# Statistics of two interleaved graphs in one bn_stats, and the top-2 steps in another order: a GNN layer and a routed FFN on one core

## The chip, the cores and the metric

The kernel runs on 1 core of one Trainium2 chip. The metric is device time in microseconds for one launch, the median of several runs. The engines are TensorE (PE, with its weight loads as PEld), VectorE (DVE), ScalarE (ACT), GpSimd (POOL) and SyncE (SP), which starts the large loads.

## The reference

128 graphs of 128 nodes with 128 channels each, float32, and one 128x128 adjacency matrix per graph. Both layers begin with a layer norm without parameters.

```
x = x + gnn(layernorm(x), adj)     # h = LN(x; gamma, beta); relu((adj @ h) @ W_rel + b_rel + h @ W_root) + input
x = x + ffn(layernorm(x))          # scores = x @ Wg + bg over 8 experts; top-2 mask, not weighted
                                   # per chosen expert: gelu(x @ W1 + b1) @ W2 + b2, summed over the two
```

So each of the 16384 tokens needs two sets of mean and variance: one of its row of the input x (the second layer norm of the GNN is worked out from the same figures), and one of its row x1, the output of the GNN layer.

## The kernel before

There are two stages. **The graph stage** works in 32 units of UB = 4 graphs. A unit's data is [128 partitions = nodes, 4 graphs, 128 channels]. Each engine has its own program, written out by hand as slots: slot n handles several units at different depths (`back(k, q, d, 8)` is the unit d slots ago). Eight slots form a body: `slots(0)` is written out, then a hardware loop runs the body for k = 1, 2, 3, then a tail. So each engine jumps backward twice, after k = 1 and after k = 2. Semaphores tie the engines together.

In slot n VectorE does the following for these units, in this order: statistics of x for unit n (`stats1`, four bn_stats of 128 channels each), `mark` of a routing pair in even slots, `last_residual` of unit n-2, `x1` of unit n-3 (it needs TensorE's `conv` of that unit), `rstds2` of unit n-4, `aggregate1` of unit n (four bn_aggr), `variances1` of unit n, `stats2` of unit n-3 (four bn_stats on x1), `ranks_of_own` in even slots (needs TensorE's `ranks`), `aggregate2` of unit n-3 (four bn_aggr, which write mean and variance into the row that is scattered later), `positions` in even slots, `variances2`, `rstds1` of unit n (needs ScalarE's square root of `variances1`), `coefs` of unit n. In odd slots the 13 steps of `top2` for a pair of units (eight graphs) are dealt out between these; each depends on the one before.

TensorE in slot n: `conv` of unit n-2, `x1_transposes` of unit n-3 (needs `x1`), `ranks` or `counts`, `z_transposes`, `gates`, `products`, `adj_transposes`. ScalarE's slot holds `stds2`, `normed`, the copies out of PSUM, `stds1` and `residual`.

GpSimd scatters each unit's rows to a table in HBM ordered by expert pair: `scatter` copies the token ids (L461), waits for `s_pos`, which `positions` raises once per two units, and issues four indirect DMAs (L468). It starts with some work on the expert weights (L446 to L451).

**The chunk stage** begins when all scatters have landed: SyncE waits for them (L416), loads sorted rows chunk by chunk, and TensorE runs the experts (L1162 to L1192). There VectorE's loop body covers 12 chunks and is run 7 times.

Counted with its waits, register arithmetic and branches, VectorE's compiled loop body has 398 instructions in the graph stage and 293 in the chunk stage.

Of the kernel before, what the change touches and what calls it, by code (L numbers as in the profile page):

```python
# [154 lines left out]
def build(nc, x, adj, W_rel, b_rel, W_root, gamma, beta, Wg, bg, W1, b1, W2, b2, table, ids, pad, out):  # L155
    rows_dram = nc.dram_tensor("rows_by_group", [NG * REGION, ROW], F32, kind="Internal").ap()

    with ExitStack() as ctx:
# [43 lines left out]
        st1 = sb("st1", [P, 2, UB, 6])  # L202
        mv1 = sb("mv1", [P, 2, UB, 2])
# [6 lines left out]
        st2 = sb("st2", [P, 2, UB, 6])  # L210
# [426 lines left out]
        def _(dve):  # L637
# [52 lines left out]
            def stats1(k, q, b):  # L690
                m = q % LOADS
                if b == 0:
                    dve.wait_ge(s_x[m], 16 * (A_DEEP // LOADS * k + q // LOADS + 1))
                last = dve.bn_stats(st1[:, q % 2, b], xin[:, m, b])  # L694
                if b == UB - 1:
                    last.then_inc(s_bn1, 1)

            def aggregate1(k, q):
                dve.wait_ge(s_bn1, 2 * (A_DEEP * k + q) + 1)
                dve.sem_inc(s_turn_dve, 1)  # L700
                for b in range(UB):
                    last = dve.bn_aggr(mv1[:, q % 2, b], st1[:, q % 2, b])
                last.then_inc(s_bn1, 1)

            def variances1(k, q):
                n, t = A_DEEP * k + q, q % 2
                dve.wait_ge(s_bn1, 2 * n + 2)
                dve.tensor_scalar(var1[:, t, 0], mv1[:, t, :, 1], EPS, None, ALU.add)

                dve.tensor_scalar(var1[:, t, 1], mv1[:, t, :, 1], 1.0 + EPS, EPS * EPS, ALU.mult, ALU.add)\  # L710
                    .then_inc(s_var1, 1)
# [5 lines left out]
            def coefs(k, q):  # L717

                n, m = A_DEEP * k + q, q % 4
                dve.wait_ge(s_rstd1, n + 1)  # L720
                dve.tensor_scalar(xr_scale[:, m], rstd1[:, m, 0], 1.0, None, ALU.add)
                dve.scalar_tensor_tensor(bias[:, m], mv1[:, q % 2, None, :, 0].to_broadcast([P, 2, UB]), -1.0,  # L722
# [9 lines left out]
            def stats2(k, q, b):  # L732
                if b == 0:
                    dve.wait_ge(s_x1, A_DEEP * k + q + 1)
                last = dve.bn_stats(st2[:, q % 2, b], row[:, q, b, 0:P])
                if b == UB - 1:
                    last.then_inc(s_bn2, 1)

            def aggregate2_wait(k, q):
                dve.wait_ge(s_bn2, 2 * (A_DEEP * k + q) + 1)  # L740
                dve.sem_inc(s_turn_dve, 1)

            def aggregate2(k, q, b):
                last = dve.bn_aggr(row[:, q, b, MEAN:VAR + 1], st2[:, q % 2, b])
                if b == UB - 1:
# [487 lines left out]
```

## Time and profile before

| | |
|---|---|
| median of 3 runs | 537.04 us (536.29 to 541.75) |
| profiled execution, span | 532.8 us |
| PE busy | 472.9 us, 89% |
| PEld busy | 463.3 us, 87% |
| DVE busy | 377.9 us, 71% |
| ACT busy | 386.1 us, 72% |
| POOL busy | 304.1 us, 57% |
| mean granted clock of TensorE | 0.952 |

The span runs from the first to the last instruction of one profiled execution; what lies around it is not in the span. Busy shares are averages over both stages. Times in the profile count from the start of the span.

### The profile page before, as it was taken

What the parts mean: (1) busy time and instruction counts of PE and PEld (TensorE: products, weight loads), DVE (VectorE), ACT (ScalarE), POOL (GpSimd) and SP (SyncE); (2) the same over time, 40 slices, a digit from 0 to 9 for tenths busy, and PEclk for the clock granted to TensorE, in tenths of its full rate; (3) what the DMA queues carried; (4) which work ended last, traced back from release to release, by engine and by line L of the source; (5) the groups of instructions that cost most, each with busy time, mean ns of one, the idle gap of its engine ahead of it and who ended that gap; (6) DMA issues with size and microseconds to landing.
All of it is one profiled execution on the core that took longest, in us unless ns stands there. A gap on an engine that the chain in (4) does not pass through costs nothing.

```text
span 532.8 us, 16373 instructions
## 1 busy us (share of the span) xinstructions
PE 472.9 (89%) x4119; PEld 463.3 (87%) x4119; DVE 377.9 (71%) x1881; ACT 386.1 (72%) x1006; POOL 304.1 (57%) x332
## 2 busy tenths in 40 slices
PE   1799999899989999402999999999999999999993
PEld 1789999899989998301999999999999999999993
DVE  3599999779879997733566767767676766777661
ACT  2588888768878887101778787887878787878781
POOL 0372766765766777662365656565655656565654
PEclk9999999979999999555899999999999999999998
DMA  8678445424443431112122222222222221222200
GB/s 241 166 234 257 128 132 160 128 84 149 131 126 120 128 122 47 41 46 79 49 75 66 73 64 79 65 76 66 78 69 77 72 77 58 73 59 67 74 26 27
DMA packets 66664, 51.82 MB, mean 97 GB/s; under 512 B 10348, under 2 KB 62326, under 8 KB 66624
## 3 DMA queue, kind: packets, MB, share of 16 engines
q1 hardware_dynamic: 56560, 34.12, 22.6%
q0 software_dynamic: 9056, 17.07, 9.5%
q10 hardware_dynamic: 1008, 0.21, 0.2%
q14 instruction: 28, 0.23, 0.2%
q8 instruction: 12, 0.20, 0.2%
HBM read 30.53 MB, written 22.59 MB: 100 GB/s over the span
## 4 chain that ended last, share of the span: by engine, by line
PE 69%; issue 9%; POOL 9%; DVE 7%; DMA 2%; ACT 1%; POOLq 1%; ACTq 1%; DVEq 0%; SPq 0%
PE bank L1192 26%; PE bank L1180 17%; POOL rows_by_group L468 8%; PE bank L1175 5%; PE bank L1162 3%; PE bank L1061 3%; PE bank L1074 3%; PE bank L1079 3%; PE bank L1098 2%; PE bank L1089 2%; PE bank L1048 2%; PE bank L1039 1%; DMA bgb<-in_L_ffn_bg 1%; DVE st L694 1%; DVE row L687 1%
## 5 line engine op out<-in xcount | busy, mean ns | idle before, releaser
L483 POOL DMA_INDIRECT out_rows<-ob,out_ids x155 | 158.0, 1020 | 127.1 <-DVE ob L1012 79.9
L613 ACT ACTIVATE gT<-bank,wbuf 128x256 f32<-128x256 f32 (+1 forms) x368 | 132.2, 442 | 53.5 <-PE bank L1180 36.1
L468 POOL DMA_INDIRECT rows_by_group<-row,pos x128 | 123.8, 967 | 76.2 <-issue 31.6
L1192 PE MATMUL bank<-wbuf,gT 128*128 128x128 f32 x1240 | 153.3, 275 | 0.8 <-ACT gT L613 0.8
L1192 PEld LDWEIGHTS bank<-wbuf,gT 128*128 128x128 f32 x1240 | 145.9, 192 | 1.0 <-ACT gT L613 1.0
L1180 PE MATMUL bank<-xsT,w1buf 128*128 128x256 f32 x756 | 106.8, 290 | 0.1
L1180 PEld LDWEIGHTS bank<-xsT,w1buf 128*128 128x128 f32 x756 | 95.4, 192 | 0.5 <-issue 0.5
L1010 DVE COPY out_ids<-row_ids 128x2 uint32<-128x2 uint32 (+1 forms) x92 | 16.2, 176 | 86.0 <-PE bank L1192 86.0
L980 DVE TENSOR_SCALAR xs<-rows 128x128 f32<-128x128 f32 x155 | 47.7, 346 | 14.2 <-DMA rows<-rows_by_group 14.2
L525 ACT ACTIVATE z<-xin,bias,rstd 128x128 f32<-128x128 f32 x128 | 52.3, 481 | 0.5 <-DVE bias L722 0.5
L593 ACT ACTIVATE w1buf<-w_hl 128x512 fp32r x63 | 40.6, 644 | 15.1 <-DMA chunk_tab<-chunk_cols 14.4
L1162 PE MATMUL bank<-tab,xs 128*128 128x128 f32 x155 | 32.8, 279 | 19.6 <-DVE xs L980 19.6
L594 ACT ACTIVATE wbuf<-experts 128x258 f32 (+1 forms) x92 | 45.8, 498 | 0.0
L549 ACT ACTIVATE xr<-xin,bias,xr_scale 128x128 f32<-128x128 f32 x96 | 40.1, 485 | 0.0
L1162 PEld LDWEIGHTS bank<-tab,xs 128*128 128x128 f32 x155 | 20.2, 144 | 20.3 <-DVE xs L980 20.3
L603 ACT ACTIVATE xsT<-bank 128x256 fp32r<-128x256 f32 x63 | 24.6, 390 | 16.8 <-PE bank L1162 16.8
L1061 PEld LDWEIGHTS bank<-w_gam,zT 128*128 128x128 f32 x256 | 35.3, 200 | 1.0
L1061 PE MATMUL bank<-w_gam,zT 128*128 128x128 f32 x256 | 35.4, 283 | 0.0
L1074 PEld LDWEIGHTS bank<-w_gam,zT 128*128 128x128 f32 x256 | 33.9, 193 | 1.3
L1098 PEld LDWEIGHTS bank<-wg,x1T 128*128 128x128 f32 x256 | 32.1, 197 | 3.2 <-ACT x1T L541 2.3
L1098 PE MATMUL bank<-wg,x1T 128*128 128x8 f32 x256 | 33.7, 258 | 1.2 <-ACT x1T L541 1.2
L1012 DVE TENSOR_TENSOR ob<-bank,xb 128x256 f32<-128x256 f32 (+1 forms) x92 | 34.4, 373 | 0.0
(141 smaller groups left out, 849.0 us busy)
## 6 DMA issues: line engine op xcount, KB each, us to landing
rows<-rows_by_group SPq DMA_DIRECT2D x63, 132.0 KB
xin<-in_x SPq DMA_DIRECT2D x32, 256.0 KB, 3.0
ain<-in_adj SPq DMA_DIRECT2D x32, 256.0 KB
rows_by_group<-pad_rows SPq DMA_DIRECT2D x4, 924.0 KB, 5.5
out_rows<-ob,out_ids POOLq DMA_INDIRECT x155
rows_by_group<-row,pos POOLq DMA_INDIRECT x128, 2.6
rows<-rows_by_group SPq DMA_DIRECT2D x29, 66.0 KB
experts<-in_L_ffn_W SPq DMA_DIRECT2D x1, 1024.0 KB, 7.8
```

The lines of the kernel that those rows point to most:

```text
L468: pool.indirect_dma_start(rows_dram, bass.IndirectOffsetOnAxis(ap=pos[:, q // 2, g:g + 1], axis=0), row[:, q, b], None).then_inc(s_scat[q] ...
L483: pool.indirect_dma_start(out, bass.IndirectOffsetOnAxis(ap=out_ids[:, m, j:j + 1], axis=0), ob[:, m, j], None, bounds_check=TOKENS - 1, o ...
L525: last = act.activation(z[:, t, b], xin[:, q % LOADS, b], ACT.Identity, bias=bias[:, q % 4, 1, b:b + 1], scale=rstd1[:, q % 4, 1, b:b + 1])
L594: act.activation(wbuf[:, m, 1, skip:PACK], experts[:, bass.ds(e, 1), skip:PACK].rearrange("p o c -> p (o c)"), ACT.Copy)\
L613: last = act.activation(gT[:, t, s, h, 0:size], ps_h[t][s][:, h, 0:size], ACT.Gelu, bias=wbuf[:, m, s, PACK - HT + h:PACK - HT + h + 1])
L980: last = dve.tensor_scalar(xs[:, t, j], rows[:, m, j, 0:P], rows[:, m, j, MEAN:MEAN + 1], rows[:, m, j, RSTD:RSTD + 1], ALU.subtract, ALU. ...
L1061: last = pe.matmul(ps_p[:, b], zT[:, t, b], w_gam[:, 0], start=False, stop=b == UB - 1, skip_group_check=True)
L1074: pe.matmul(ps_c[t][:, b], zT[:, t, b], w_gam[:, 1], start=False, stop=False, skip_group_check=True)
L1098: last = pe.matmul(ps_g[:, UB * t + b], x1T[:, t, b], wg[:, :], start=True, stop=True)
L1162: last = pe.transpose(ps_xs[t][:, j * P:(j + 1) * P], xs[:, t, j], ident)
L1180: last = pe.matmul(ps_h[t][s][:, h], w1buf[:, m, s, w, h * P:(h + 1) * P], xsT[:, t, v], start=w + v == 0, stop=w == 1)
L1192: last = pe.matmul(ps_y[t][:, j], gT[:, t, s, h, j * P:(j + 1) * P], wbuf[:, m, s, HID + h * P:HID + (h + 1) * P], start=s + h == 0, stop= ...
```

## The change

One bn_stats per two graphs takes the place of one per graph. It reads the two graphs interleaved (channel by channel, graph b and graph b+1 in turn, a step of 512 bytes between neighbours), so that the even elements are one graph and the odd ones the other. Its six outputs are count, mean and summed squared deviation of the even elements and of the odd ones, so they are both graphs' statistics and no bn_aggr follows. The variance is the third figure divided by 128, which goes into the multiply of `variances1` and `variances2`. A new tensor_copy, `means2`, writes mean and the third figure of x1 into the row; nothing reads the second of these later. The two stand-alone increments of `s_turn_dve` go, too. `last_residual` moves behind `x1` and `rstds2`. The 13 top-2 steps are dealt out between fewer instructions, and the last two come after `coefs`.

```diff
--- before.py
+++ after.py
@@ -199,15 +199,14 @@
         xin = sb("xin", [P, LOADS, UB, P])
         ain = sb("ain", [P, LOADS, UB, P])
 
-        st1 = sb("st1", [P, 2, UB, 6])
-        mv1 = sb("mv1", [P, 2, UB, 2])
+        st1 = sb("st1", [P, 2, UB, 3])
         var1 = sb("var1", [P, 2, 2, UB])
         std1 = sb("std1", [P, 2, 2, UB])
         rstd1 = sb("rstd1", [P, 4, 2, UB])
         xr_scale = sb("xr_scale", [P, 4, UB])
         bias = sb("bias", [P, 4, 2, UB])
 
-        st2 = sb("st2", [P, 2, UB, 6])
+        st2 = sb("st2", [P, 2, UB, 3])
         var2 = sb("var2", [P, 2, UB])
         std2 = sb("std2", [P, 2, UB])
         z = sb("z", [P, 2, UB, P])
@@ -688,38 +687,37 @@
                     .then_inc(s_x1, 1)
 
             def stats1(k, q, b):
+
                 m = q % LOADS
                 if b == 0:
                     dve.wait_ge(s_x[m], 16 * (A_DEEP // LOADS * k + q // LOADS + 1))
-                last = dve.bn_stats(st1[:, q % 2, b], xin[:, m, b])
-                if b == UB - 1:
+                last = dve.bn_stats(st1[:, q % 2, b:b + 2].rearrange("p b v -> p (b v)"),
+                                    xin[:, m, b:b + 2].rearrange("p b c -> p c b"))
+                if b == UB - 2:
                     last.then_inc(s_bn1, 1)
 
-            def aggregate1(k, q):
-                dve.wait_ge(s_bn1, 2 * (A_DEEP * k + q) + 1)
-                dve.sem_inc(s_turn_dve, 1)
-                for b in range(UB):
-                    last = dve.bn_aggr(mv1[:, q % 2, b], st1[:, q % 2, b])
-                last.then_inc(s_bn1, 1)
-
-            def variances1(k, q):
-                n, t = A_DEEP * k + q, q % 2
-                dve.wait_ge(s_bn1, 2 * n + 2)
-                dve.tensor_scalar(var1[:, t, 0], mv1[:, t, :, 1], EPS, None, ALU.add)
-
-                dve.tensor_scalar(var1[:, t, 1], mv1[:, t, :, 1], 1.0 + EPS, EPS * EPS, ALU.mult, ALU.add)\
+            def variances1(k, q, w):
+                n, t = A_DEEP * k + q, q % 2
+                if w == 0:
+                    dve.wait_ge(s_bn1, n + 1)
+                    dve.tensor_scalar(var1[:, t, 0], st1[:, t, :, 2], 1.0 / P, EPS, ALU.mult, ALU.add)
+                    return
+
+                dve.tensor_scalar(var1[:, t, 1], st1[:, t, :, 2], (1.0 + EPS) / P, EPS * EPS, ALU.mult, ALU.add)\
                     .then_inc(s_var1, 1)
 
             def rstds1(k, q):
                 dve.wait_ge(s_std1, A_DEEP * k + q + 1)
                 dve.reciprocal(rstd1[:, q % 4], std1[:, q % 2]).then_inc(s_rstd1, 1)
 
-            def coefs(k, q):
+            def coefs(k, q, w):
 
                 n, m = A_DEEP * k + q, q % 4
-                dve.wait_ge(s_rstd1, n + 1)
-                dve.tensor_scalar(xr_scale[:, m], rstd1[:, m, 0], 1.0, None, ALU.add)
-                dve.scalar_tensor_tensor(bias[:, m], mv1[:, q % 2, None, :, 0].to_broadcast([P, 2, UB]), -1.0,
+                if w == 0:
+                    dve.wait_ge(s_rstd1, n + 1)
+                    dve.tensor_scalar(xr_scale[:, m], rstd1[:, m, 0], 1.0, None, ALU.add)
+                    return
+                dve.scalar_tensor_tensor(bias[:, m], st1[:, q % 2, None, :, 1].to_broadcast([P, 2, UB]), -1.0,
                                          rstd1[:, m], ALU.mult, ALU.mult).then_inc(s_coef, 1)
 
             def last_residual(k, q):
@@ -732,22 +730,18 @@
             def stats2(k, q, b):
                 if b == 0:
                     dve.wait_ge(s_x1, A_DEEP * k + q + 1)
-                last = dve.bn_stats(st2[:, q % 2, b], row[:, q, b, 0:P])
-                if b == UB - 1:
+                last = dve.bn_stats(st2[:, q % 2, b:b + 2].rearrange("p b v -> p (b v)"),
+                                    row[:, q, b:b + 2, 0:P].rearrange("p b c -> p c b"))
+                if b == UB - 2:
                     last.then_inc(s_bn2, 1)
 
-            def aggregate2_wait(k, q):
-                dve.wait_ge(s_bn2, 2 * (A_DEEP * k + q) + 1)
-                dve.sem_inc(s_turn_dve, 1)
-
-            def aggregate2(k, q, b):
-                last = dve.bn_aggr(row[:, q, b, MEAN:VAR + 1], st2[:, q % 2, b])
-                if b == UB - 1:
-                    last.then_inc(s_bn2, 1)
-
             def variances2(k, q):
-                dve.wait_ge(s_bn2, 2 * (A_DEEP * k + q) + 2)
-                dve.tensor_scalar(var2[:, q % 2], row[:, q, :, VAR], EPS, None, ALU.add).then_inc(s_var2, 1)
+                dve.wait_ge(s_bn2, A_DEEP * k + q + 1)
+                dve.tensor_scalar(var2[:, q % 2], st2[:, q % 2, :, 2], 1.0 / P, EPS, ALU.mult, ALU.add)\
+                    .then_inc(s_var2, 1)
+
+            def means2(k, q):
+                dve.tensor_copy(row[:, q, :, MEAN:VAR + 1], st2[:, q % 2, :, 1:3])
 
             def rstds2(k, q):
                 dve.wait_ge(s_std2, A_DEEP * k + q + 1)
@@ -839,47 +833,45 @@
                     pair = A_DEEP // 2 * k + q // 2 - (2 if q % 2 else 3)
                     choice = top2(pair, (q - 5) % A_DEEP) if choosing else iter(())
                     if unit(k, q):
-                        for b in range(UB):
+                        for b in range(0, UB, 2):
                             stats1(k, q, b)
                     if placing:
                         mark(pair)
-                    if unit(k, q, 2):
-                        last_residual(*back(k, q, 2, A_DEEP))
                     if unit(k, q, 3):
                         x1(*back(k, q, 3, A_DEEP))
                     if unit(k, q, 4):
                         rstds2(*back(k, q, 4, A_DEEP))
                     next(choice, None)
-                    if unit(k, q):
-                        aggregate1(k, q)
+                    if unit(k, q, 2):
+                        last_residual(*back(k, q, 2, A_DEEP))
                     next(choice, None)
                     if unit(k, q):
-                        variances1(k, q)
-                    for b in range(UB):
-                        next(choice, None)
+                        for w in range(2):
+                            variances1(k, q, w)
+                            next(choice, None)
+                    for b in range(0, UB, 2):
                         if unit(k, q, 3):
                             stats2(*back(k, q, 3, A_DEEP), b)
-                    next(choice, None)
+                        next(choice, None)
                     if placing:
                         ranks_of_own(pair)
                     if unit(k, q, 3):
-                        aggregate2_wait(*back(k, q, 3, A_DEEP))
-                    for b in range(UB):
-                        if unit(k, q, 3):
-                            aggregate2(*back(k, q, 3, A_DEEP), b)
-                        next(choice, None)
+                        variances2(*back(k, q, 3, A_DEEP))
+                    next(choice, None)
+                    if unit(k, q, 3):
+                        means2(*back(k, q, 3, A_DEEP))
+                    next(choice, None)
                     if placing:
                         positions(pair, (q // 2 + 1) % 4)
-                    if unit(k, q, 3):
-                        variances2(*back(k, q, 3, A_DEEP))
-                    next(choice, None)
                     if isinstance(k, int) and A_DEEP * k + q == 1:
                         fold_constants()
                     if unit(k, q):
                         rstds1(k, q)
                     next(choice, None)
                     if unit(k, q):
-                        coefs(k, q)
+                        for w in range(2):
+                            coefs(k, q, w)
+                            next(choice, None)
                     for _ in choice:
                         pass
                     if isinstance(k, int) and k + q == 0:
```

## Rows read from the trace of the kernel before

**Rows 1.** The page's second part: TensorE's granted clock in 40 equal slices

```profile
PEclk9999999979999999555899999999999999999998
```

**Rows 2.** Chain that ended last, in order of time: start us, us, what

```profile
27.17 0.69 DVE row L687
...
45.66 0.61 DVE row L687
...
101.28 2.82 issue
...
152.96 2.97 issue
...
242.54 2.27 DMA rows_by_group<-row,pos
```

**Rows 3.** GpSimd in order of time: start us, us, what [idle before <-releaser]

```profile
49.45 1.15 POOL L468 DMA_INDIRECT rows_by_group<-row,pos  x1 [12.74 <-DVE pos L831]
...
110.02 0.98 POOL L468 DMA_INDIRECT rows_by_group<-row,pos  x1 [2.58 <-DVE pos L831]
...
124.06 0.98 POOL L468 DMA_INDIRECT rows_by_group<-row,pos  x1 [3.27 <-DVE pos L831]
...
153.39 0.98 POOL L468 DMA_INDIRECT rows_by_group<-row,pos  x1 [0.84 <-POOL row L461]
...
161.13 0.97 POOL L468 DMA_INDIRECT rows_by_group<-row,pos  x1 [2.77 <-DVE pos L831]
...
242.54 0.96 POOL L468 DMA_INDIRECT rows_by_group<-row,pos  x1 [0.30 <-issue]
```

**Rows 4.** TensorE in order of time around the two stalls, columns as above

```profile
106.36 1.02 PE L1089 MATMUL bank<-tab,row 128*128 128x128 f32 x4 [1.98 <-DVE row L687]
...
115.40 0.60 PE L1089 MATMUL bank<-tab,row 128*128 128x128 f32 x4
...
150.09 0.60 PE L1089 MATMUL bank<-tab,row 128*128 128x128 f32 x4
...
158.12 0.66 PE L1089 MATMUL bank<-tab,row 128*128 128x128 f32 x4 [2.06 <-DVE row L687]
```

**Rows 5.** VectorE in order of time, first instruction after each backward jump

```profile
104.23 0.87 DVE L694 BATCH_NORM_STATS2 st<-xin 128x6 f32<-128x128 f32 x4 [2.83 <-issue]
...
156.05 0.87 DVE L694 BATCH_NORM_STATS2 st<-xin 128x6 f32<-128x128 f32 x4 [3.00 <-issue]
```

**Rows 6.** Busy time (and records) of PE, PEld, DVE, ACT, POOL by window; clock, DMA, GB/s

```profile
104.23:156.05 51.82, 49.84 (x434) 48.48 (x432) 42.40 (x265) 40.85 (x106) 33.19 (x42) 0.93 0.41 126
...
297.00:332.00 35.00, 35.00 (x311) 35.00 (x311) 24.49 (x101) 28.47 (x77) 20.52 (x21) 1.00 0.24 71
```

**Rows 7.** VectorE's waits from 262 to 515: us in total, times, longest us

```profile
DVE out_ids L1010 <- PE bank L1192: 77.5, 87, 1.7
```

**Rows 8.** VectorE's groups to 215 us: xcount | busy us, mean ns | idle before

```profile
L694 DVE BATCH_NORM_STATS2 st<-xin 128x6 f32<-128x128 f32 x128 | 27.7, 278 | 6.3 <-issue 5.8 <-DMA xin<-in_x 0.4
...
L702 DVE BATCH_NORM_AGGREGATE mv<-st 128x2 f32<-128x6 f32 x128 | 11.7, 153 | 0.5 <-DVE st L694 0.3
...
L687 DVE SCALAR_TENSOR_TENSOR row<-bank,xr 128x512 f32<-128x512 f32 x32 | 21.9, 684 | 1.0 <-issue 1.0
```

**Rows 9.** The same view from 215 us: one operation at two widths

```profile
L988 DVE TENSOR_TENSOR xb<-rows,b_pair 128x256 f32<-128x256 f32 x63 | 26.2, 415 | 0.0
...
L988 DVE TENSOR_TENSOR xb<-rows,b_pair 128x128 f32<-128x128 f32 x29 | 8.1, 280 | 0.0
```

**Rows 10.** The start: VectorE and TensorE in order of time, before the first scatter

```profile
33.36 3.23 DVE L708 TENSOR_SCALAR var<-mv 128x4 f32<-128x4 f32 x1
...
40.23 0.66 PE L1089 MATMUL bank<-tab,row 128*128 128x128 f32 x4 [0.42 <-DVE row L687]
...
47.57 0.38 DVE L826 TENSOR_TENSOR rank_m<-bank,onehot 128x224 f32<-128x224 f32 x1
...
48.15 0.36 DVE L831 TENSOR_REDUCE pos<-rank_m 128x8 uint32<-128x224 f32 x1
```

## Prediction, made before the changed kernel ran

> **What bounds the kernel now.** I read the chain of waits first, because the shares of busy time mix two stages. The change touches only VectorE's program in the graph stage, so the question is what sets the end of that stage. The granted clock in 40 slices [rows 1] shows the gap between the stages: it reads 5 in the 17th to 19th slice, after 213 us, where TensorE has run out of graphs and the last rows are still being scattered.
>
> Read backwards, the chain [rows 2] goes from the first load of sorted rows to the landing of a scatter that GpSimd issued at 242.54 us. From there it follows GpSimd's scatters. GpSimd's own order of time [rows 3] says why. Before a unit's first scatter it idles 0.84 us behind its own id copy even when nothing is late (153.39). A unit then takes 5.87 us (124.06 to 153.39 is five units). TensorE has almost the same pace: 115.40 to 150.09 is six units, 5.78 us each [rows 4]. So GpSimd never catches up: any microsecond it waits for positions is a microsecond at the end of the stage. It waited for VectorE's positions once at the start (first scatter at 49.45) and three times later, 2.58, 3.27 and 2.77 us before 110.02, 124.06 and 161.13 [rows 3]. Less 0.84 each, these three cost 1.74 + 2.43 + 1.93 = 6.1 us.
>
> Where do those three come from? VectorE sits idle 2.83 and 3.00 us ahead of its first `stats1` at 104.23 and 156.05, and the view names no releaser but "issue" [rows 5]; the chain has the same two pieces [rows 2]. 51.8 us lie between them, the time of eight slots, and these are the two places where VectorE jumps back to the head of the loop. `x1` comes late, and TensorE waits 1.98 us at 106.36 and 2.06 us at 158.12 for it [rows 4]. After the first gap the clock drops as well: over 51.8 us the granted clock is 0.93 [rows 6], and from 106.36 to the next `x1_transposes` at 115.40 a slot takes 9.04 us instead of 5.78, 3.3 us more [rows 4]. The wait before 124.06 is that loss arriving at GpSimd. The reader should see one cause, two stalled jumps, behind all three waits.
>
> **The change part by part.** *Instructions.* Between the two jumps VectorE shows 265 records [rows 6]. Per unit the change takes out two bn_stats and four bn_aggr for each of the two norms, 12, and adds `means2`: 11 fewer, 88 per body, leaving 177. Two stand-alone semaphore increments per unit go too, so a compiled body of 398 falls to at most 398 - 88 - 16 = 294.
>
> *The jump.* The trace does not say what the stalled jump waits for. It does offer a second loop: in the chunk stage VectorE has 101 records per 35 us [rows 6], a compiled body of 293, and jumps back every 35 us. There its longest wait in 253 us is 1.7 us, all of it put down to TensorE, and no piece is called issue [rows 7]. So a body of 398 stalls 3 us at each of two jumps and one of 293 at none. The new body, at most 294, is at the second one's size. I take the stall as gone. Bounds: nothing gained at the jumps (the stall stays), or all of the 6.1 us of waits, which includes the clock drop, since without the 1.98 us gap TensorE has no idle time there.
>
> The Trainium skill, Runtime: NRT & Kernel Launch, section Instruction fetch mechanics, says that an engine other than TensorE holds 512 instructions in two blocks of 256, and that a jump to one outside those blocks waits for a fetch. By that rule 398 instructions lie in three blocks unless they start early in one, and 294 mostly in two; the time would be the one forecast here. That the trace has one stalling and one smooth loop agrees with it; that it is the block and not something else in the loops, no row shows.
>
> *Cost of the new statistics.* A bn_stats of 128 takes 0.216 us of VectorE's busy time (27.7 over 128), a bn_aggr 0.091 (11.7 over 128) [rows 8]. Doubling the width of a tensor_tensor from 128 to 256 adds 0.135 us [rows 9], so the new one should cost 0.351. Per two units: 16 x 0.216 = 3.5 becomes 8 x 0.351 = 2.8, minus 16 x 0.091 = 1.5 for bn_aggr, plus 2 x 0.1 for `means2`: 2.0 us less. VectorE's load was 42.40 over four pairs, 10.6 [rows 6]; it becomes 8.6 against GpSimd's 11.7. No row has a bn_stats with a step of 512 bytes. Lower bound 0.351; upper bound 0.62, by the 0.684 us of the 128x512 operation [rows 8], as if each element took two turns. At 0.62 the load is 10.8, still under 11.7, so either end lies beside GpSimd's work. I take the lower one.
>
> The Trainium skill, SBUF — State Buffer, section Door 1: The DMA port swizzle, says that reads which leave a 16-byte line at each element pay a penalty. This pattern does so always; at twice the stream that is the upper bound above, and the sum would lose about 1 us at the start.
>
> *Reordering.* In even slots `x1` comes earlier by the 0.25 us of `last_residual`. In odd slots the top-2 chain has less beside it, and its last two steps lie behind `coefs`. VectorE then waits for ScalarE's square root, and finishes the slot about as late as before. With the jumps smooth and GpSimd setting the pace this costs nothing; if the stall stays, it eats the saving at the jump. `last_residual` only frees buffers that ScalarE's `residual` frees later anyway. `means2` stands behind `variances2`, ahead of `positions`, in place of four bn_aggr, some 0.15 us less.
>
> *The start.* Here VectorE is on the path: `x1` holds TensorE 0.42 us at 40.23 [rows 10], and it is a piece of the chain at 27.17 and 45.66 [rows 2], where I put its hold on TensorE at 0.3 us each. From 33.36 to 36.57 a tensor_scalar sits 3.23 us while GpSimd works on the weights [rows 10]; that ends when GpSimd ends, whatever I save before. After it come `stats2` and `stats1` at 0.1 us less each, no bn_aggr (0.38), `last_residual` out of the way (0.25), 0.8 us. I count 1.1 us for TensorE. From `ranks_of_own` at 47.57 to `positions` at 48.15 lie 0.58 us, which become 0.4 [rows 10]. First scatter 1.3 us earlier; bounds 0.3 (slow statistics) and 1.8.
>
> *Sum.* 1.3 + 6.1 = 7.4 us, and the chunk stage follows at once, since its chunk table is made from counts, which end with TensorE's part of the stage and not with the scatters. Span 532.8 - 7.4 = 525.4. The median of the runs lies 4.2 us above the span (537.04 against 532.8), which I carry over: 537.04 - 7.4 = **529.6 us**. GpSimd's unbroken series from 48.1 us is then the bound; the next thing that could be late is TensorE's pace, which is 0.09 us per unit faster.
>
> **The rivals.** *A: the stalls stay.* For it: two loops are little evidence, and both have more than one difference. Then the start gives 1.3 us and the path from jump to `positions` some 0.4 (shorter statistics, no bn_aggr, `x1` ahead of `last_residual`, less the later end of the odd slot): 1.7 us, 535.3. TensorE's gap stays near 1.9 us, and whether the clock falls behind it was different at the two jumps: the 9th slice, after the first, shows 7, the 12th, around the second, 9 [rows 1]. Without a drop it would be up to 3 us less, 532; *B: with one behind both*, the 3.3 us reach GpSimd after the second jump too, about 3.1 of them unabsorbed: 538.4.
>
> *C, the slower side: the interleaved read is dear.* What is free on VectorE per two units is 11.7 - 8.6 = 3.1 us, over 8 statistics 0.39 each. Up to 0.74 us an instruction it is hidden; this is the point from which it decides. At three turns per element (0.351 + 2 x 0.27 = 0.89) the load is 12.9, 1.2 us over, times 16 pairs 19 us, less the 7.4: 549. Against it: the same engine's 128x256 operations show no sign of it, but none has this step.
>
> *D: the change gains at the jumps, but the profiled execution was a bad one.* If the runs behind the median had no clock drop, 2.4 of the 6.1 us are not theirs to win: 532.0.
>
> **How the numbers follow.** Forecast (stall gone) 0.60; D 0.12; A with or without the drop 0.18; B 0.05; C 0.05. The likeliest case, with the start's bounds, runs from 528.5 to 531. The range reaches down to 526.5 for a smoother chunk stage and up over D and A to 536.5. About 1% (5.4 us) is what a measurement of this kernel can tell from no change. Faster by more needs less than 531.7: the forecast case and a third of D, 0.62. Within 1%: the rest of D, A and B, 0.33. Slower: C, 0.05.
>
> **What the profile of the changed kernel would show.** The idle "issue" ahead of `stats1` near 104 and 154 us: gone, or under 0.5 us. GpSimd's waits for positions: one, at the start, near 48 us, and then units of 5.87 us to an end near 236. Clock 1.00 through the loop. The 128x6 statistics near 0.41 us a record and 177 records between the jumps. Wrong would be: the issue piece of 3 us at the jumps with GpSimd still waiting (A, B), VectorE at over 95% with statistics above 0.74 us (C), or a first scatter not before 49 us.

## The result, and the profile of the changed kernel

The changed kernel takes 554.50 us (median of 4 runs, 553.43 to 557.43). The kernel before took 537.63 us beside it (4 runs). The ratio is 1.033, with a 95% interval of 1.029 to 1.038: it is 17 us slower, where 7.4 us less was forecast. The profiled execution has a span of 551.5 us, against 532.8. Medians and ranges here and below are over all executions, while ratios leave out those more than 1.5% above the fastest of their kernel.

First the page of the changed kernel: busy time by engine, the granted clock in 40 slices, and the queue that fetches instructions (packets, MB, share).

```profile
PE 480.0 (87%) x4119; PEld 468.3 (85%) x4119; DVE 360.3 (65%) x1529; ACT 386.6 (70%) x1006; POOL 305.0 (55%) x332
...
PEclk9999999999999995559999899899898998999998
...
q14 instruction: 47, 0.39, 0.3%
```

The clock row no longer has the 7 in the 9th slice that [rows 1] had. But behind the gap between the stages, where [rows 1] reads 9 up to the last slice, an 8 now stands in five slices (the 23rd, 26th, 29th, 31st and 34th). The loss is regular, and it lies in the stage that the change doesn't touch.

**The graph stage did what was forecast.** VectorE in order of time, the first instruction after each backward jump (start us, us, what, idle before and its releaser):

```profile
101.35 0.77 DVE L694 BATCH_NORM_STATS2 st<-xin 128x6 f32<-128x256 f32 x2 [0.40 <-issue]
...
147.59 0.77 DVE L694 BATCH_NORM_STATS2 st<-xin 128x6 f32<-128x256 f32 x2 [0.33 <-issue]
```

In [rows 5] the same idle time was 2.83 and 3.00 us. GpSimd in order of time shows its first scatter and its last:

```profile
48.62 1.15 POOL L467 DMA_INDIRECT rows_by_group<-row,pos  x1 [10.33 <-DVE pos L825]
...
235.79 0.96 POOL L467 DMA_INDIRECT rows_by_group<-row,pos  x1 [0.30 <-issue]
```

GpSimd's waits up to 240 us, in total, times, and the longest:

```profile
POOL rows_by_group L467 <- POOL row L460: 25.9, 30, 0.9
...
POOL rows_by_group L467 <- DVE pos L825: 10.3, 1, 10.3
```

It waits for positions once, at the start, where [rows 3] had three later waits as well. The last scatter starts 6.75 us earlier than in [rows 3] (235.79 against 242.54).

**The chunk stage gives back more than that.** From the last scatter to the end of the span there were 532.8 - 242.54 = 290.3 us; now there are 551.5 - 235.79 = 315.7, so 25.4 us more. The chain that ended last, in order of time, names the place:

```profile
235.79 2.28 DMA rows_by_group<-row,pos
...
299.34 3.06 issue
...
339.17 2.71 issue
...
378.19 2.82 issue
...
417.76 2.72 issue
...
456.75 2.77 issue
...
496.48 2.60 issue
```

These six pieces are 39.4 us apart on average: one per body of 12 chunks, which is run seven times and so jumps back six times. VectorE around the first of them:

```profile
299.06 0.28 DVE L990 COPY xsT_narrow<-bank 128x128 f32<-128x128 f32 x1
304.24 0.17 DVE L1002 COPY out_ids<-row_ids 128x2 uint32<-128x2 uint32 x1 [4.90 <-PE bank L1184]
...
307.31 0.17 DVE L1002 COPY out_ids<-row_ids 128x2 uint32<-128x2 uint32 x1 [0.79 <-issue]
```

and TensorE:

```profile
298.76 1.84 PE L1184 MATMUL bank<-wbuf,gT 128*128 128x128 f32 x15
...
301.55 1.95 PE L1184 MATMUL bank<-wbuf,gT 128*128 128x128 f32 x16
305.92 0.43 PE L1154 MATMUL bank<-tab,xs 128*128 128x128 f32 x2 [2.42 <-DVE xs L972]
306.76 1.63 PE L1172 MATMUL bank<-xsT,w1buf 128*128 128x256 f32 x10 [0.41 <-DVE xsT L993]
```

The view puts VectorE's 4.90 us down to TensorE, but the matmuls that L1002 waits for had ended at 298.76 + 1.84 = 300.60; it comes 3.6 us after them. TensorE had work for two more steps, until 301.55 + 1.95 = 303.50, and then waited 2.42 us for `xs` (L972), which VectorE issues behind L1002. This is the stall at a backward jump as in [rows 5], now in the chunk loop, where [rows 7] had a longest wait of 1.7 us. VectorE's waits from 236 to 540 us:

```profile
DVE out_ids L1002 <- PE bank L1184: 101.2, 83, 4.9
...
DVE out_ids L1002 <- issue: 4.8, 6, 0.8
```

The table by windows (length; busy time and records of PE, PEld, DVE, ACT, POOL; clock; DMA; GB/s) prices it. The first row is the graph loop between its jumps, the second a body of 12 chunks, the third and the fifth are what follows the first stall, the fourth is the stretch with all six, and the last is the stretch with the sixth:

```profile
101.35:147.59 46.24, 46.24 (x433) 45.30 (x432) 37.76 (x176) 40.73 (x104) 32.51 (x40) 1.00 0.46 136
297.00:336.00 39.00, 36.17 (x303) 35.75 (x302) 24.02 (x100) 28.03 (x75) 19.96 (x20) 0.96 0.23 64
308.00:310.00 2.00, 2.00 (x11) 2.00 (x11) 1.05 (x5) 1.00 (x3) 1.01 (x2) 0.50 0.23 66
256.00:512.00 256.00, 241.23 (x2035) 238.09 (x2035) 161.08 (x658) 187.66 (x501) 135.53 (x132) 0.97 0.23 64
...
310.00:312.00 2.00, 2.00 (x14) 2.00 (x14) 1.43 (x8) 1.08 (x3) 1.16 (x2) 0.69 0.48 133
...
493.00:532.00 39.00, 36.64 (x320) 36.12 (x319) 25.28 (x104) 29.06 (x78) 21.52 (x21) 1.00 0.21 58
```

From 256 to 512 us, which holds all six stalls, TensorE is idle 256 - 241.23 = 14.8 us, 2.5 per stall. Behind the idle time the granted clock is at its lower level, 1.2 GHz (0.50 over 2 us), and then 0.69 over 2 us; that costs 1.0 + 0.6 = 1.6 us. It follows five of the six stalls (the five slices that read 8); behind the sixth the clock stays at 1.00. So the clock costs 8 us in all, and together these are 23 of the 25.4 us; where the rest goes, these rows don't show. The same stretch of the kernel before has TensorE busy without a break:

```profile
256.00:512.00 256.00, 256.00 (x2257) 256.00 (x2256) 176.77 (x723) 208.12 (x557) 147.86 (x145) 1.00 0.24 69
```

### The profile page after: what moved, and what is told of

Same layout as the page of the kernel before. It is cut to its first block, busy times and chain, and to the rows that moved or that the text cites. A ratio compares the mean times of both kernels' runs of the same rounds, so it can differ in the third digit from the quotient of the medians.

```text
span 551.5 us, 15891 instructions
## 1 busy us (share of the span) xinstructions
PE 480.0 (87%) x4119; PEld 468.3 (85%) x4119; DVE 360.3 (65%) x1529; ACT 386.6 (70%) x1006; POOL 305.0 (55%) x332
## 4 chain that ended last, share of the span: by engine, by line
PE 47%; POOL 20%; issue 19%; DVE 6%; DVEq 3%; DMA 2%; POOLq 1%; ACT 1%; ACTq 1%; SPq 0%
PE bank L1184 22%; POOL rows_by_group L467 19%; PE bank L1172 16%; PE bank L1167 4%; PE bank L1154 3%; DVEq L955 2%; DMA bgb<-in_L_ffn_bg 1%; POOL row L460 1%; DVE var L740 1%; DVE xs L972 1%; PE bank L1053 0%; DVE xb L980 0%; DVE wbuf L965 0%; DMA rows_by_group<-row,pos 0%; DMA rows<-rows_by_group 0%
## 5 line engine op out<-in xcount | busy, mean ns | idle before, releaser
L1184 PE MATMUL bank<-wbuf,gT 128*128 128x128 f32 x1240 | 155.9, 277 | 0.8 <-ACT gT L612 0.8
L1184 PEld LDWEIGHTS bank<-wbuf,gT 128*128 128x128 f32 x1240 | 148.5, 194 | 1.0 <-ACT gT L612 1.0
L1172 PE MATMUL bank<-xsT,w1buf 128*128 128x256 f32 x756 | 111.2, 298 | 2.1 <-DVE xsT L993 1.6
L1172 PEld LDWEIGHTS bank<-xsT,w1buf 128*128 128x128 f32 x756 | 99.7, 200 | 4.5 <-issue 4.4
L1002 DVE COPY out_ids<-row_ids 128x2 uint32<-128x2 uint32 (+1 forms) x92 | 15.7, 171 | 110.4 <-PE bank L1184 105.5
L1154 PE MATMUL bank<-tab,xs 128*128 128x128 f32 x155 | 34.1, 288 | 32.9 <-DVE xs L972 32.9
L972 DVE TENSOR_SCALAR xs<-rows 128x128 f32<-128x128 f32 x155 | 47.6, 345 | 14.8 <-DMA rows<-rows_by_group 14.8
```

Source lines behind the costliest of these rows:

```text
L972: last = dve.tensor_scalar(xs[:, t, j], rows[:, m, j, 0:P], rows[:, m, j, MEAN:MEAN + 1], rows[:, m, j, RSTD:RSTD + 1], ALU.subtract, ALU. ...
L1154: last = pe.transpose(ps_xs[t][:, j * P:(j + 1) * P], xs[:, t, j], ident)
L1172: last = pe.matmul(ps_h[t][s][:, h], w1buf[:, m, s, w, h * P:(h + 1) * P], xsT[:, t, v], start=w + v == 0, stop=w == 1)
L1184: last = pe.matmul(ps_y[t][:, j], gT[:, t, s, h, j * P:(j + 1) * P], wbuf[:, m, s, HID + h * P:HID + (h + 1) * P], start=s + h == 0, stop= ...
```

## What changed in a loop that the change leaves alone

Nothing in the chunk loop is edited, and its body still compiles to 293 instructions on VectorE. What moved is its place. Counted in VectorE's compiled program, the loop began at instruction 903 before and begins at 673 now, since the three parts ahead of it are shorter: what stands ahead of the graph loop by 86 instructions (237 to 151), the graph loop's body by 126 (398 to 272, where at most 294 was forecast), and its tail by 18 (268 to 250). The instruction queue moved 28 packets (0.23 MB, 8 KB each) before and 47 after. Two jumps stalled before and six now, and (47 - 28) / 4 is 4.8 packets per further stalled jump. That points to jumps that have to fetch instructions. The times of the packets say the same. From 314 to 512 us, a stretch with five of the six stalls, the changed kernel's queue moves this (packets, MB, share):

```profile
q14 instruction: 25, 0.20, 0.4%
```

In the kernel before, whose chunk loop is smooth, the same stretch has no packet on this queue.

Theories at that point:

- **Placement.** A loop's backward jump stalls or not by where its body lies against the borders of the blocks in which instructions are fetched. Then idle instructions ahead of the loop, which only shift it, make and unmake the stall.
- **Rival: interplay.** Something in the new order, such as the semaphores' states at the entry or the earlier start of the stage, upsets the chunk loop. Then a shift does nothing.
- **Within placement:** how large a block is. The Trainium skill, Runtime: NRT & Kernel Launch, section Instruction fetch mechanics, speaks of a window of two blocks of 256; the experiments below test it.

The idle instructions are stand-alone increments of `s_turn_dve`, which the kernel before used and nobody waits for. They stand in VectorE's program between the graph stage and the chunk stage ("mid"), or ahead of the graph loop, where the expert weights are folded ("early"). They count 1 instruction each:

```diff
             dve.wait_ge(s_rep, 4)
+            for _ in range(230):
+                dve.sem_inc(s_turn_dve, 1)
             dve.wait_ge(s_tbm, 16)
```

## Experiments

**e1: the changed kernel, its chunk loop put back to 903** (mid 230, the diff above).

> The changed kernel with 230 idle semaphore increments on VectorE between its two loops, in the time in which it waits for the first sorted rows. The chunk loop's first instruction then stands at number 903 of VectorE's program again, as in the kernel before (the changed kernel has it at 673). Placement (a jump stalls when the loop's body lies badly in the blocks in which instructions are fetched): the six 3 us stalls in the chunk stage vanish, the graph stage stays as in the changed kernel, about 530 us, at least 20 us under the changed kernel. Rival, the chunk stage is slower because it now starts earlier or because of what the graph stage leaves behind (rows, queues, clock): nothing but the address moves, so about 554 us as for the changed kernel. Rival, body size alone: also 554 us, as 293 instructions stay 293.

535.94 us (4 runs, 534.87 to 536.79); ratio to before 0.997 (0.991 to 1.003). No piece of the chain over 2 us is left at a jump of VectorE, and the instruction queue moves 18 packets. So 18.6 us come back by a shift alone: placement holds, the rival falls. The time misses the expectation, because the 230 increments are not free. VectorE in order of time:

```profile
224.36 0.29 DVE L949 TENSOR_SCALAR drop<-drop 128x256 f32<-128x256 f32 x1
248.48 0.43 DVE L966 CAST w1buf<-w_hl 128x512 fp32r x1 [23.82 <-issue]
```

That is 23.82 / 230 = 0.10 us each, which ends about 7 us after the first sorted rows could have been used (TensorE waits 26.0 us for `xs`, against 18.8 in the changed kernel).

**e2: the same with 256**, chunk loop at 929.

```diff
-            for _ in range(230):
+            for _ in range(256):
```

> The control of the run before: 256 increments instead of 230. Placement in blocks of 256 instructions: the body lies as in the changed kernel, the six stalls stay, 554 us, and the increments themselves cost nothing, as VectorE waits there about 15 us for rows. If it is instead the distance or any padding that helps, this comes out near 530 us as well. If the padding is dear, both come out later than expected by the same amount.

562.18 us (558.63 to 564.66); ratio 1.046 (1.038 to 1.053). The chain has six pieces of 2.64 to 2.86 us again. 26 increments more than in e1 cost 26.2 us, of which 2.7 are their issue: the stalls are back, and a shift of 256 leaves the changed kernel's state as it was. The expected 554 us took the increments as free and is missed by 8.

**e3: the kernel before, its chunk loop moved from 903 to 929** (mid 26).

```diff
+            for _ in range(26):
+                dve.sem_inc(s_turn_dve, 1)
```

> The kernel before, unchanged but for 26 idle increments between VectorE's two loops. The chunk loop then stands at 929, which is 256 more than in the changed kernel. Placement: the chunk stage gets six stalls of about 3 us and clock drops behind some, about 25 us more than before, 562 us. Rival (the slowness comes from the new statistics, the new order or the earlier start): no difference from 537 us.

559.72 us (555.22 to 564.25); ratio 1.039 (1.030 to 1.047), with nothing of the change in it. The chain of this kernel, in order of time:

```profile
102.31 3.03 issue
...
152.51 2.75 issue
...
307.96 2.67 issue
...
347.36 2.87 issue
...
385.47 2.63 issue
```

and three more at 423.30, 461.40 and 501.14: the two old stalls and six new ones, and 59 packets on the instruction queue. This is the strongest evidence: 26 idle instructions, 2.7 us of issue beside a wait for rows, slow the untouched kernel by 24 us. In its profiled execution, 23.3 us longer, 20.7 of them lie behind the last scatter (245.06 to 556.1, 311.0 us against 290.3).

**e4: the kernel before, with both loops shifted** (early 30, mid 226), to a place where two blocks of 256 would hold the graph loop too.

```diff
+                for _ in range(30):      # ahead of the graph loop: body at 267
+                    dve.sem_inc(s_turn_dve, 1)
...
+            for _ in range(226):         # chunk loop at 1159
+                dve.sem_inc(s_turn_dve, 1)
```

> The kernel before with 30 idle increments ahead of the graph loop and 226 between the loops: the graph loop's body of 398 instructions now starts at 267 instead of 237, the chunk loop at 1159 (903 + 256, as placed before). Placement: 398 instructions fit into two blocks of 256 from there, so the two stalls of 3 us in the graph stage vanish without any change of the statistics, the chunk stage stays smooth, and the time falls by the 6 us that GpSimd waited, to about 531 us. Rival, body size alone (a body of 398 always stalls): 537 us.

548.71 us (542.32 to 551.48); ratio 1.017 (1.008 to 1.026). The chunk loop is smooth, but the chain still has 2.94 us at 104.02 and 3.03 at 152.54: the expectation failed for the graph loop. The 226 increments cost as in e1 (TensorE waits 25.7 us for `xs`, against 18.3 before). The profiled execution is the fastest of the four (542.3 us, mean clock 0.952); the others take 547 to 551 us at 0.935 or 0.936, and what they lost, no trace shows. A window of two blocks of 256 doesn't describe this.

**e5: the changed kernel with 40**, chunk loop at 713. If the period is 128, this is a smooth place that costs few instructions.

```diff
+            for _ in range(40):
+                dve.sem_inc(s_turn_dve, 1)
```

> The changed kernel with 40 idle increments between the loops; the chunk loop stands at 713. Theory 4x128: instructions are fetched in blocks of 128 (each fetch packet of the instruction queue carries 8 KB), of which four are held and one is being fetched ahead, so that a jump is smooth when its body lies within three blocks. The placements so far (a body of 293 smooth at 903 and 1159, stalling at 673 and 929; one of 272 smooth at 151) then put block borders at 44 to 69 more than multiples of 128, and 713 is smooth. The 40 increments take about 0.1 us each, 4 us, inside the 15 us that VectorE waits for rows. So no stalled jump, about 530 us, faster than both kernels by 1.2%. Theory 2x256, two blocks of 256: no single border fits all seven loops seen; by the nearest one (border between 172 and 197) a body of 293 at 713 spans three blocks and stalls, 554 us.

**527.21 us** (6 runs, 526.56 to 528.60); ratio to before 0.983 (0.978 to 0.988). It beats both kernels, as expected, and a window of two blocks of 256 had 554 us. Span 525.1 us, 17 packets on the instruction queue. VectorE in order of time, and the stretch by windows:

```profile
228.49 0.48 DVE L966 CAST w1buf<-w_hl 128x512 fp32r x1 [5.50 <-issue]
...
241.02 0.60 DVE L974 TENSOR_SCALAR xs<-rows 128x128 f32<-128x128 f32 x2 [11.72 <-DMA rows<-rows_by_group]
```

```profile
256.00:512.00 256.00, 256.00 (x2261) 256.00 (x2259) 176.35 (x724) 207.30 (x555) 151.10 (x148) 1.00 0.24 68
```

The increments end 11.7 us before the rows arrive, so they cost nothing. From the last scatter (235.58) to the end are 289.5 us, as in the kernel before (290.3).

**e6: the changed kernel with 24**, chunk loop at 697, to find the border.

```diff
+            for _ in range(24):
+                dve.sem_inc(s_turn_dve, 1)
```

> The same with 24 increments, chunk loop at 697. Theory 4x128 leaves this open and the run places the border: smooth (near 530 us) if borders lie at 44 to 57 more than multiples of 128, stalled (near 554 us) if at 58 to 69. Theory 2x256: stalled.

554.76 us (1 run), six stalls: VectorE idles 4.23 to 4.77 us at each jump, against 4.44 to 4.90 in the changed kernel, and the instruction queue moves 47 packets. The border lies between 697 and 713 for this body.

**e7: the new statistics in the old order of the slot**, mid 40. `last_residual` ahead of `x1`, and the top-2 steps dealt out as before.

```diff
+                    if unit(k, q, 2):
+                        last_residual(*back(k, q, 2, A_DEEP))
                     if unit(k, q, 3):
                         x1(*back(k, q, 3, A_DEEP))
...
-                        last_residual(*back(k, q, 2, A_DEEP))
```

> The new statistics in the old order of the slot (last_residual ahead of x1; top-2 steps dealt out as before, two at a time where statistics fell away), with the 40 increments, so that both loops lie as in the run with 40. If the statistics and the shorter body are the gain: 530 to 531 us, GpSimd waits for positions only at the start. If the new order is needed: the start is later by the 0.25 us of last_residual and the exposed top-2 steps, and the odd slots longer; up to 1 us more than the run with 40. The old order of steps in itself cannot stall a jump.

529.21 us (10 runs, 527.59 to 535.53); ratio 0.988 (0.983 to 0.992), which overlaps e5's interval. The first scatter starts at 49.38 and the last at 236.83, against 48.34 and 235.58 in e5. In both, GpSimd's work on the weights begins at the same time (22.68 and 22.66), so with the new statistics the new order is worth about 1 us at the start. The medians lie 2.0 us apart.

**e8: the new order with the old statistics** and bn_aggr: `last_residual` behind `x1`, `variances2` ahead of `positions`, the top-2 steps left in place, both loops at their places in the kernel before.

```diff
-                    if unit(k, q, 2):
-                        last_residual(*back(k, q, 2, A_DEEP))
                     if unit(k, q, 3):
                         x1(*back(k, q, 3, A_DEEP))
...
+                        last_residual(*back(k, q, 2, A_DEEP))
```

> The old statistics (bn_stats per graph and bn_aggr) in the new order of the slot; the bodies and their places are those of the kernel before, 398 at 237 and 293 at 903. Placement: the two jumps of the graph loop stall 3 us as before, the chunk loop is smooth, GpSimd waits three times, and the order is worth at most a microsecond: 536 to 538 us, the same as before. If the order were the gain: near 532 us.

533.68 us (10 runs, 531.27 to 536.17); ratio 0.994 (0.990 to 0.998). The graph jumps stall 2.98 and 3.02 us ahead of `stats1` (106.29, 154.64), the chunk loop is smooth. It is a little faster than expected, and GpSimd waits for positions twice behind the start and not three times (its first scatter is late, at 51.92, since GpSimd's work on the weights began at 24.21). In its profile no clock drop follows the first stall (mean clock 0.958, against 0.952). Executions with a mean clock of 0.958 can be compared: four of e8 take 531.7 to 533.4 us, five of the kernel before 532.7 to 533.8, so at the same clock the order is worth about 0.8 us by medians (532.5 against 533.2). Such executions are five of 23 in the kernel before; whether the new order makes clock drops rarer, e8's ten runs don't settle.

**e9: the changed kernel with its graph loop put at 183** (early 32), chunk loop at 745 (mid 40), a place forecast smooth. This undoes only the gain.

```diff
+                for _ in range(32):      # ahead of the graph loop
+                    dve.sem_inc(s_turn_dve, 1)
...
+            for _ in range(40):
+                dve.sem_inc(s_turn_dve, 1)
```

> The run with 40 increments (527.2 us) with 32 more ahead of the graph loop, in the time in which VectorE waits for the last small weights. The graph loop's body of 272 then starts at 183 instead of 151, the chunk loop at 745. Theory 4x128 with borders at 58 to 69 more than multiples of 128 (the run with 24 increments stalled): the graph body now reaches into a fourth block, so the two jumps of the graph loop stall 3 us with the new statistics and the new order in place, GpSimd waits for positions after each, the chunk loop stays smooth, 531 to 535 us. Rival, a shorter body is what counts in the graph stage: 527 us.

536.33 us (10 runs, 533.96 to 539.32); ratio 0.997 (0.992 to 1.001). A body of 272 stalls at both graph jumps, and GpSimd waits for positions again:

```profile
105.48 0.76 DVE L696 BATCH_NORM_STATS2 st<-xin 128x6 f32<-128x256 f32 x2 [4.83 <-issue]
...
157.65 0.76 DVE L696 BATCH_NORM_STATS2 st<-xin 128x6 f32<-128x256 f32 x2 [3.51 <-issue]
```

```profile
POOL rows_by_group L467 <- DVE pos L827: 23.2, 5, 10.3
```

Against e5 this costs 9 us: the span (534.6 against 525.1) and the last scatter (244.58 against 235.58) say the same. The first scatter starts at 48.26, against 48.34 in e5, so the early increments cost nothing at the start. The time lies above the 531 to 535 us expected, as both stalls are longer than 3 us. So a shorter body was not enough to take the stall away; its place took it away.

**e10: the changed kernel with 128**, chunk loop at 801.

```diff
+            for _ in range(128):
+                dve.sem_inc(s_turn_dve, 1)
```

> The changed kernel with 128 increments between the loops, chunk loop at 801. Theory 4x128: the period is 128, so this lies just as the changed kernel itself: six stalled jumps, near 555 us. If the period is 256 and no smaller, this place has not been seen and may be smooth: near 530 us. The increments take 13 us, inside VectorE's wait for rows.

553.13 us (1 run), six stalls of 2.62 to 3.10 us. A shift of 128 leaves the state as it was; 40, 72 and 230 change it.

All placements together (body length; instruction at which it begins):

| Body | Smooth | Stalls about 3 us at each jump |
|---|---|---|
| 272 | 151 (changed, e5, e7) | 183 (e9) |
| 293 | 713 (e5), 745 (e9), 903 (before, e1, e8), 1159 (e4) | 673 (changed), 697 (e6), 801 (e10), 929 (e2, e3) |
| 398 | none | 237 (before), 267 (e4) |

One description fits all: blocks of 128 instructions, with borders 58 to 69 past the multiples of 128 in this count; a jump is smooth when the body touches at most three blocks. The packets agree with the size: at the same six stalls the instruction queue moves 47 in the changed kernel, 48 with 128 more instructions (e10) and 49 with 256 more (e2). Body 293 from 713 ends at 1005: with borders at 64 past, 704, 832 and 960 begin three blocks. From 673 it begins one block sooner and touches four. 398 exceeds 384 and can't lie in three. With a single border every 256 it fails: modulo 256 the smooth places of the 293 are 135, 135, 201 and 233 and the bad ones 33, 161, 161 and 185, which alternate; modulo 128 the smooth ones are 7, 7, 73 and 105 and the bad ones 33, 33, 33 and 57, one run each. Here the measurements decide against two blocks of 256; that a jump out of the window costs a fetch, which the same section of the Trainium skill states, the packets and the stalls bear out. Why three blocks, and what happens with blocks of other kernels' programs, these runs don't show.

## Why the prediction was wrong

**The step that failed** is "the chunk stage follows at once", and under it the choice at *The jump*: "The new body, at most 294, is at the second one's size. I take the stall as gone." I took the body's size for what decides. It isn't: 293 is smooth or stalls by its place, and so is 272. In the graph loop the wrong reason gave the right answer by luck of placement (151 is smooth, 183 is not). In the chunk loop I costed a shorter program ahead of it at nothing, and it moved the loop 230 instructions forward, into four blocks. That is the 25.4 us. The last sentence of that part said that no row shows whether it is the block; no rival followed from that doubt. It should have been one: "the other loop moves too". Six jumps at TensorE's gap of about 2 us [rows 4], without or with the 3.3 us of a clock drop, would have given 12 to 32 us, from rows that stood there.

The prediction weighed the Trainium skill's two blocks of 256 (Runtime: NRT & Kernel Launch, Instruction fetch mechanics) too, but asked only whether a body fits in them, not where its borders fall after the edit, and only of the loop that is edited.

**What held.**

- *The three waits as one cause.* Both stalls fell to 0.40 and 0.33 us, the clock in the loop went from 0.93 [rows 6] to 1.00, and all three waits for positions went. 6.1 us forecast; the last scatter came 6.75 us earlier, less 0.83 at the start, so 5.9. e9 brings stalls and waits back together.
- *The start.* 1.3 us forecast, 0.83 measured (48.62 against 49.45), inside the bounds of 0.3 and 1.8. The long tensor_scalar did end when GpSimd ended, but GpSimd began later: its work on the weights starts when the load of the experts lands, at 23.37 instead of 21.81. The load came later, which nothing in the change asks for: over the twelve profiled executions this work starts anywhere from 21.81 to 24.58 in either kernel. At equal starts the change gives 0.95 us (e2, also from 21.81, has its first scatter at 48.50) or 2.3 (e10 from 22.92 at 48.16, e3 from 22.86 at 50.48), so the 0.83 holds the later load as well, and 1.3 lies between the two by luck more than by its terms. VectorE in order of time and, below it, GpSimd:

```profile
34.80 3.36 DVE L740 TENSOR_SCALAR var<-st 128x4 f32<-128x4 f32 x1
```

```profile
23.37 2.07 POOL L445 TENSOR_TENSOR b_pair<-b2b 128x896 f32<-128x896 f32 x1 [22.11 <-DMA experts<-in_L_ffn_b]
...
33.95 4.19 POOL L450 TENSOR_TENSOR w_hl<-experts,w_hl 128x2048 fp32r<-128x2048 f32 x1
```

- *The new statistics.* 0.351 us of busy time each was forecast. VectorE's groups up to 215 us:

```profile
L733 DVE BATCH_NORM_STATS2 st<-row 128x6 f32<-128x256 f32 x64 | 25.5, 420 | 0.0
L694 DVE BATCH_NORM_STATS2 st<-xin 128x6 f32<-128x256 f32 x64 | 24.3, 421 | 1.2 <-issue 0.7 <-DMA xin<-in_x 0.4
```

  25.5 / 64 = 0.40 and 0.38, with 420 ns a record, against the 415 of the contiguous 128x256 operation in [rows 9]. The step of 512 bytes shows no price, and rival C falls, though the time ended on its side. The Trainium skill's penalty for leaving a 16-byte line (SBUF — State Buffer, Door 1) doesn't show on VectorE here. VectorE's load between the jumps is 37.76 us for four pairs, 9.4 per two units where 8.6 was forecast and 11.7 was the limit: the statistics account for 0.3 of the difference and `means2` (L744, 5.5 us for 32, 0.17 each where 0.1 was taken) for 0.1; the rest stays open.
- *Reordering* was costed at about zero beyond its 0.25 us at the start. e7 puts the dealing out and `last_residual` at 1 us of the first scatter; e8 is 4.4 us under the kernel before by medians with both stalls left, of which 0.8 us is left at equal clock.
- *The sum.* e5 is the forecast case: the change, with both loops at a smooth place. Its span is 525.1 us, and 525.4 was forecast. Its time is 527.2, not 529.6, because the 4.2 us carried over from median to span were partly another execution's: time less span is 2.85 us for the changed kernel and 1.9 for e5.

**The rivals.** A and B (the stalls stay) did not happen in the graph stage; their mechanism happened in the other one. e9, which is A with clock drops, takes 536.3, near the 535.3 to 538.4 worked out for them. D, that the profiled execution was a bad one, did not hold as the forecast put it: 18 of the 23 runs of the kernel before beside e5 lie between 532.7 us (mean clock 0.958) and 540.1 (0.942), and the profiled one (532.8 in span, 0.952) lies in their faster half. e5's six runs spread over 2 us, but nine of e7's ten, with smooth jumps as well, over 6, so the stalls are not the only source of scatter. The chances were added 0.02 off: 0.60 and a third of 0.12 make 0.64 for faster, not 0.62, and leave 0.31 within 1%.

## What to carry to other kernels

An engine's loops share one program. Before costing an edit at nothing elsewhere, count the instructions that it adds or takes away ahead of each later loop on the same engine, and see where those bodies come to lie; an "issue" piece of about 3 us ahead of the first instruction after each backward jump, with more packets on the instruction queue, is the sign. The remedy can be a few dozen idle instructions in a place where the engine waits anyway: 40 of them here turned 554.5 into 527.2 us. And two loops with one stalling are a reason to vary the place, not to settle on the size.

## What the runs showed of the hardware

- A stalled backward jump of VectorE costs about 2.6 to 3.1 us (4.83 and 3.51 in e9) and about 5 packets of 8 KB. In the chunk loop, where TensorE is the bound, TensorE then idles 2.5 us, and behind five of six such stalls it lost 1.6 us more to the lower clock. The stage behind the last scatter grew by 4.2 us per stalled jump (25.4 / 6) in the changed kernel and by 3.5 (20.7 / 6) in e3.
- A packet of the instruction queue holds 128 of VectorE's instructions, by 47, 48 and 49 packets at 0, 128 and 256 added instructions. A body of 293 or 272 instructions jumps back smoothly at five of the ten places seen and stalls at the other five, by where it begins.
- A stand-alone semaphore increment takes VectorE 0.10 us of issue (23.82 us for 230).
- bn_stats over 128x256 with a 512-byte step between neighbours takes 0.42 us, as long as a contiguous 128x256 tensor_tensor (0.415).
